# A recommendation network on one core: four tiles of 128 rows in turn, gates computed with rows on partitions, and a first cross layer that keeps the tile's rows as TensorE weights and streams fp32 rows of K0

### What does this kernel compute?

```python
target = item_table[item_id] + gelu(_ln(item_emb_d128 @ mm_w + mm_b, ...))      # (512, 128)
seq_emb = item_table[item_seq]                                                  # (512, 50, 128)
x = concat([t, seq_emb, t - seq_emb, t * seq_emb], -1)
scores = (relu(x @ aw1 + ab1) @ aw2 + ab2)[..., 0]                              # aw1: (512, 64)
weights = softmax(where(item_seq == 0, -1e9, scores), axis=1)
hist_feat = einsum('bs,bsd->bd', weights, seq_emb)
sparse = stack([like_feat, view_feat, item_id_feat, item_img_feat, hist_feat], axis=1)
z = mean(sparse, axis=-1)
w = sigmoid(relu(z @ se_w1 + se_b1) @ se_w2 + se_b2)
se = sparse * w[:, :, None]
vids = einsum('bfd,fde->bfe', se[:, :4], bil_W)
p = [vids[:, i] * se[:, j] for i in range(4) for j in range(i + 1, 5)]          # 10 products
dnn_in = concat([se.reshape(B, -1), stack(p, 1).reshape(B, -1)], axis=1)        # (512, 1920)
xc = dnn_in
for i in range(2):
    xc = dnn_in * (xc @ cross_K[i] + cross_bias[i]) + xc                        # cross_K: (2, 1920, 1920)
h = gelu(_ln(xc @ w1 + b1, ...)); h = gelu(_ln(h @ w2 + b2, ...))               # w1: (1920, 512), w2: (512, 256)
return sigmoid(h @ w3 + b3)[:, 0]
```

### What does the change do?

- The batch goes in four tiles of 128 rows, five chunks of ten sequence positions to a tile. GpSimd takes its indices straight from the loaded index tile, and the chunk loops are written out.
- Gates and products are made with rows on partitions: VectorE computes the gates with per-row scalars, the products of the known fields are made ahead without gates, and a tile's x0 (128 x 1920) is scaled by the gates and turned by 15 transposes.
- The first cross layer has the tile's x0 blocks as TensorE weights, and K0's rows move as plain fp32 in one pass, two matmuls of up to 512 columns to a "unit" (one k, one half of the columns), 120 units in all. No hi and lo of K0 is made. K0 is read once per tile through eleven slots of 512 KB.
- Five units stand between the parts of each chunk from chunk 5 on (75 units); 45 units follow the last chunk. The result (rows on partitions) is multiplied by x0, turned back (60 transposes) and split into hi and lo for layer 2, whose three passes stay as they are, as does the MLP.

```diff
-            def load_block(l, m, n, j):
-                sp.wait_ge(s_wl, n - 1)
-                sp.dma_start(w_raw[:, j, :].rearrange("p (k n) -> p k n", k=KT),
-                             K[l, :, :, bass.ds(m * P, P)]).then_inc(s_raw[j], 16)
...
+            for u in range(UNITS):
+                h, k = u // KT % 2, u % KT
+                if u >= SLOTS:
+                    sp.wait_ge(s_un, u - SLOTS + 1)
+                sp.dma_start(slots[u % SLOTS][:, 0:HALF_N[h]],
+                             K_ROWS[0, k, :, h * SLOT:h * SLOT + HALF_N[h]]).then_inc(s_kr[u % SLOTS], 16)
...
-                    for q in range(CW):
-                        nc.gpsimd.indirect_dma_start(
-                            seq[:, r, q // CH, q % CH, :], None, table,
-                            bass.IndirectOffsetOnAxis(ap=idx_g[:, r, q:q + 1], axis=0)).then_inc(s_rows[r], 16)
+            for n in range(NC):
+                if n >= RING:
+                    pool.wait_ge(s_slot, n - RING + 1)
+                t, s0 = n // CPT, n % CPT * CW
+                for q in range(CW):
+                    nc.gpsimd.indirect_dma_start(
+                        seq[n % RING][:, q, :], None, table,
+                        bass.IndirectOffsetOnAxis(ap=idx[:, t, s0 + q:s0 + q + 1], axis=0))\
+                        .then_inc(s_rows[n % RING], 16)
...
+            def half_done(i):
+                t, h = i // 2, i % 2
+                for j in range(2):
+                    if j:
+                        dve.wait_ge(s_un, KT * (i + 1))
+                    else:
+                        dve.wait_ge(s_acc, i + 1)
+                    b = 2 * h + j
+                    cols = x0b[t % 2][:, b * BANK:b * BANK + acc_width(b)]
+                    nc.vector.tensor_tensor(cols, pA[:, j * BANK:j * BANK + acc_width(b)], cols, ALU.mult)\
+                        .then_inc(s_x1b, 1)
...
-                    mm(acc, hi, x[:, gs, 0, k, :], start=(k == 0), stop=False)
-                    mm(acc, hi, x[:, gs, 1, k, :], start=False, stop=False)
-                    ins = mm(acc, lo, x[:, gs, 0, k, :], start=False, stop=(k == KT - 1))
...
+            def unit(u):
+                i, k = u // KT, u % KT
+                t, h = i // 2, i % 2
+                accs = [pA[:, j * BANK:j * BANK + acc_width(2 * h + j)] for j in range(2)]
...
+                pe.wait_ge(s_kr[u % SLOTS], 16 * (u // SLOTS + 1))
+                for j in range(2):
+                    ins = mm(accs[j], x0T[:, t, k, :], slots[u % SLOTS][:, j * BANK:j * BANK + acc_width(2 * h + j)],
+                             start=False, stop=(k == KT - 1))
...
+            for n in range(NC):
+                u, last = PER * (n - FIRST), n + 1 == NC
+                ends = n % CPT == CPT - 1
+                if n >= FIRST:
+                    for m in range(PER - 1):
+                        unit(u + m)
+                chunk_hidden(n)
+                if round_at(n) is not None:
+                    x1_turn(round_at(n), n)
+                if x0_at(n) is not None:
+                    unit(u + PER - 1)
+                    x0_turn(x0_at(n), n + 1, n)
+                if not ends:
+                    chunk_turn(n + 1)
+                if n >= FIRST and x0_at(n) is None:
+                    unit(u + PER - 1)
+                chunk_scores(n)
...
+                if n == FIRST - 1:
+                    x0_turn(0, n + 1, n + 1)
+                if ends and not last:
+                    chunk_turn(n + 1)
...
+            for u in range(POST, POST + MID):
+                unit(u)
+            x0_turn(NT - 1, NC, NC)
```

More of the change, by code:

```diff
@@ L55, in wait @@
     def wait(self, behind=0):
[L57 to L66, removed]
+        self.eng.wait_ge(self.sem, self.n - behind)
 def build(nc, a, ident_in, iota_in, out):
@@ L91, in build, with round_at, half_at, x0_at @@
     K2 = N2 // P
-    assert D == P and 2 * HID == P and B == 4 * P and S % 10 == 0 and NL == 2
-    assert KT % 2 == 1 and NW1 * W1K == KT and KT >= CPG + 5 and K2 == 2
-    L0B, L1, MLP0 = KT, 2 * KT, 3 * KT
+    assert D == P and 2 * HID == P and B == 4 * P and S % CW == 0 and NL == 2 and SE == 2
+    assert KT == 15 and NW1 * W1K == KT and K2 == 2 and NF == 5
+    MLP0 = KT
     ITEMS = MLP0 + NW1
+    HALF_N = (2 * BANK, TD - 2 * BANK)
+    UNITS = 2 * NT * KT
+    SLOTS = 11
+    SLOT = 2 * BANK
+    FIRST = CPT
+    PER = 5
+    POST = PER * (NC - FIRST)
+    assert POST % KT == 0
+    def round_at(n):
+        at = n - FIRST - 3
+        return 2 * (at // 3) + at % 3 if at >= 0 and at % 3 < 2 else None
+    def half_at(n):
+        at = n - FIRST - 2
+        return at // 3 if at >= 0 and at % 3 == 0 else None
+    def x0_at(n):
+        return n // CPT - 1 if n > FIRST and n % CPT == 0 else None
     R_CB, R_G1 = 0, NL * KT
@@ L120, in sem, with __init__, put @@
             return ctx.enter_context(nc.semaphore(name))
[L127 to L131, removed]
+        class Region:
+            def __init__(self, stack):
+                self.stack, self.used = stack, 0
+            def put(self, name, shape, dt=F32):
                 n = 1
@@ L148, in build @@
[L148 to L171, removed]
+                self.used += n
+                return sb(name, shape, dt, self.stack)
+            def fill(self, name, to):
+                assert to >= self.used, (name, self.used, to)
+                if to > self.used:
+                    self.put(name, [P, to - self.used])
@@ new lines, in build @@
+        TILE = KT * P
+        with ExitStack() as stack:
+            r = Region(stack)
+            emb = r.put("emb", [P, NT, D])
+            emb_t = r.put("emb_t", [P, NT, P])
+            img_hat = r.put("img_hat", [P, NT, D])
+            levels_i = r.put("levels_i", [LV, 2, B], I32)
+            levels_f = r.put("levels_f", [LV, 2, B])
+            vec_rows = r.put("vec_rows", [NR, P])
+            aw1 = r.put("aw1", [P, 4, HID])
+            mm_w = r.put("mm_w", [P, D])
+            cate = r.put("cate", [LV, D])
+            mm_b = r.put("mm_b", [1, D])
+            b_in = r.put("b_in", [LOW + 1, N1 + N2])
+            r.fill("fill_x0", 3 * TILE)
+            s_t = r.put("s_t", [P, CW * P])
+            act_h = r.put("act_h", [P, HALF_C])
+            r.fill("fill_x0_end", 4 * TILE)
@@ new lines, in build @@
+        with ExitStack() as stack:
+            x0T = sb("x0T", [P, NT, KT, P], F32, stack)
+        x2_hi = sb("x2_hi", [P, NT, KT, P], F32R)
+        with ExitStack() as stack:
+            r = Region(stack)
+            fields_t = r.put("fields_t", [P, NV, B])
+            one_hot = r.put("one_hot", [LV, 2, B])
+            masked = r.put("masked", [P, NT * S])
+            r.fill("fill_x1_0", 2 * TILE)
+            fv = [r.put("fv0", [P, 2, 2 * NV, D])]
+            r.fill("fill_x1_1", 4 * TILE)
+            fv.append(r.put("fv1", [P, 2, 2 * NV, D]))
+            r.fill("fill_x1_2", 6 * TILE)
+            seq = [r.put(f"seq{i}", [P, CW, D]) for i in range(3)]
+            r.fill("fill_x1_3", 8 * TILE)
@@ new lines, in build @@
+        with ExitStack() as stack:
+            hat1 = sb("hat1", [P, NT, N1], F32, stack)
+            h1_t = sb("h1_t", [P, K1, B], F32, stack)
+            hat2 = sb("hat2", [P, NT, N2], F32, stack)
+            h2_t = sb("h2_t", [P, K2, B], F32, stack)
+        x1 = sb("x1", [P, NT, 2, KT, P], F32R)
+        with ExitStack() as stack:
+            r = Region(stack)
+            seq += [r.put(f"seq{i}", [P, CW, D]) for i in range(3, RING)]
+            p_t = r.put("p_t", [P, CW * P])
+            x0b = [r.put(f"x0b{i}", [P, TD]) for i in range(2)]
+            r.fill("fill_x2_lo", 4 * TILE)
@@ new lines, in build, with units_under @@
+        x2_lo = sb("x2_lo", [P, NT, KT, P], F32R)
+        with ExitStack() as stack:
+            slots = [sb(f"k_slot{i}", [P, SLOT], F32, stack) for i in range(SLOTS)]
+        w_raw, w_hi, w_lo = [], [], []
+        for j in range(2):
+            w_raw.append(sb(f"w_raw{j}", [P, TILE]))
+            w_hi.append(sb(f"w_hi{j}", [P, TILE], F32R))
+            w_lo.append(sb(f"w_lo{j}", [P, TILE], F32R))
+        def units_under(which):
+            lo, hi = which * TILE, (which + 1) * TILE - 1
+            return 1 + max(u for u in range(UNITS) if lo // SLOT <= u % SLOTS <= hi // SLOT)
@@ L292, in build, with by_tile, acc_width, x1_part @@
         SMALL, LATE = [], []
[L296 to L306, removed]
+        def by_tile(x):
+            return x.rearrange("p (t n) -> p t n", t=NT)
+        def acc_width(b):
+            return min(BANK, TD - b * BANK)
+        def x1_part(h, r):
+            t, b = r // 4, r % 4
+            return x1[:, t, h, 4 * b:4 * b + acc_width(b) // P, :]
+        def turned_part(r):
+            return pM[:, 0:acc_width(r % 4)].rearrange("p (k n) -> p k n", n=P)
         def first_acc(t):
@@ new lines, in _ @@
+            chunk_copy(0)
+            level_rows()
+            for n in range(NC):
+                if round_at(n) is not None:
```

(219 more changed lines are left out.)

852 lines of the change are left out of this document (319 added, 533 removed).

### What does the profiler show before the change?

One profiled execution on the slowest core, in us unless ns is written; L12 is line 12 of the kernel. 1 busy time (PEld: TensorE's weight loads), 2 busy tenths in 40 slices (PEclk: granted clock), 3 DMA queues, 4 the chain that ended last, 5 costly groups with the idle time before them and its releaser, 6 DMA issues.

```text
span 632.2 us, 8670 instructions
## 1 busy us (share of the span) xinstructions
PE 549.5 (87%) x3111; PEld 455.1 (72%) x3111; DVE 348.4 (55%) x676; ACT 199.7 (32%) x284; POOL 221.2 (35%) x218
## 2 busy tenths in 40 slices
PE   2675766578878987889999999999999999999997
PEld 1443544355567866778899999988888888888885
DVE  1257473446765755666778566654555546463144
ACT  1431110011454653445454333322121313122214
POOL 6777777777877877760000000000000000000011
PEclk9998665665888887888989999999999999999998
DMA  4821122111344434552545666663333342312100
GB/s 95 212 51 50 50 51 54 49 51 50 101 111 110 109 104 109 138 142 63 149 136 154 187 184 179 178 182 87 85 103 107 80 123 63 112 63 86 51 0 1
DMA packets 99761, 63.38 MB, mean 100 GB/s; under 512 B 6273, under 2 KB 94529, under 8 KB 99737
## 3 DMA queue, kind: packets, MB, share of 16 engines
q1 hardware_dynamic: 93209, 49.68, 28.6%
q0 software_dynamic: 6528, 13.38, 8.1%
HBM read 63.04 MB, written 0.00 MB: 100 GB/s over the span
## 4 chain that ended last, share of the span: by engine, by line
PE 54%; POOL 31%; issue 10%; DMA 2%; DVE 2%; ACT 1%; POOLq 0%; SPq 0%; DVEq 0%; ACTq 0%
POOL seq L437 30%; PE pA L1098 15%; PE pA L1100 14%; PE pA L1099 14%; DMA seq<-in_L_rec_item_table,idx_g 2%; PE pT L1192 2%; PE pT L1194 2%; PE pT L1193 2%; PE pT L1022 1%; PE pH L1194 1%; PE pH L1192 1%; POOL id_rows L426 1%; PE pH L1193 1%; ACT weighed L481 0%; PE pT L1074 0%
## 5 line engine op out<-in xcount | busy, mean ns | idle before, releaser
L437 POOL DMA_INDIRECT seq<-in_L_rec_item_table,idx_g x200 | 212.4, 1062 | 61.0 <-issue 60.7
L492 ACT CAST w_hi<-w_raw 128x1920 fp32r<-128x1920 f32 (+1 forms) x50 | 88.2, 1766 | 187.4 <-PE pA L1100 164.5
L1098 PE MATMUL pA<-xd,w_hi 128*128 128x256 f32 x450 | 135.6, 301 | 0.0
L1099 PE MATMUL pA<-xd,w_hi 128*128 128x256 f32 x450 | 132.1, 294 | 0.0
L1100 PE MATMUL pA<-xd,w_lo 128*128 128x256 f32 x450 | 131.7, 293 | 0.0
L755 DVE TENSOR_TENSOR w_lo<-w_raw,w_hi 128x1920 fp32r<-128x1920 f32 (+1 forms) x50 | 105.8, 2115 | 41.9 <-ACT w_hi L492 41.9
L446 POOL TENSOR_TENSOR spread<-spread,minus_half 128x1 f32<-128x1 f32 x8 | 4.4, 550 | 340.2 <-DVE spread L962 340.2
L1098 PEld LDWEIGHTS pA<-xd,w_hi 128*128 128x128 f32 x450 | 91.9, 204 | 3.5 <-issue 3.5
L1099 PEld LDWEIGHTS pA<-xd,w_hi 128*128 128x128 f32 x450 | 91.8, 204 | 0.0
L1100 PEld LDWEIGHTS pA<-xd,w_lo 128*128 128x128 f32 x450 | 91.2, 203 | 0.0
L1098 PE MATMUL pA<-xe,w_hi 128*128 128x512 f32 x225 | 87.6, 390 | 0.0
(11 more groups left out here) (165 smaller groups left out, 615.5 us busy)
## 6 DMA issues: line engine op xcount, KB each, us to landing
w_raw<-in_L_rec_cross_K SPq DMA_DIRECT2D x45, 960.0 KB, 5.6
w_raw<-in_L_rec_w SPq DMA_DIRECT2D x5, 768.0 KB, 4.6
seq<-in_L_rec_item_table,idx_g POOLq DMA_INDIRECT x200, 2.6
w<-in_L_rec_w SPq DMA_DIRECT2D x1, 512.0 KB
emb<-in_r_item_emb_d SPq DMA_DIRECT2D x1, 256.0 KB
bil_w<-in_L_rec_bil_W SPq DMA_DIRECT2D x1, 256.0 KB
aw<-in_L_rec_aw SPq DMA_DIRECT2D x1, 128.0 KB
idx<-in_r_item_seq SPq DMA_DIRECT2D x1, 100.0 KB, 2.3
```

Source lines behind the costliest of these rows:

```text
L437: nc.gpsimd.indirect_dma_start(seq[:, r, q // CH, q % CH, :], None, table, bass.IndirectOffsetOnAxis(ap=idx_g[:, r, q:q + 1], axis=0)).the ...
L492: nc.scalar.copy(w_hi[:, j, 0:width], w_raw[:, j, 0:width]).then_inc(s_wh, 1)
L1098: mm(acc, hi, x[:, gs, 0, k, :], start=(k == 0), stop=False)
L1099: mm(acc, hi, x[:, gs, 1, k, :], start=False, stop=False)
```

### How long did it take before?

| | before |
|---|---|
| time, median of 3 (lowest to highest) | 628.96 us (628.38 to 630.47) |
| profiled execution, its own time / its span | 634.04 us / 632.2 us |
| TensorE busy / weight load busy | 549.5 us (87%) / 455.1 us (72%) |
| VectorE / ScalarE / GpSimd busy | 348.4 / 199.7 / 221.2 us |
| HBM read | 63.04 MB |
| chain that ended last, by engine | PE 54%, POOL 31%, issue 10%, DMA 2%, DVE 2%, ACT 1% |

### What happened to the run time?

The edit cost 1.5% of the run time.

| | before | after |
|---|---|---|
| time, median | 629.72 us (628.38 to 632.23, 4 runs) | 640.33 us (635.54 to 640.58, 4 runs) |
| ratio, with 95% interval | | 1.0151 [1.0100, 1.0202] |
| profiled execution, its own time / span | 634.04 / 632.2 us | 635.54 / 633.4 us |
| TensorE busy / weight load busy | 549.5 / 455.1 us | 565.3 / 372.9 us |
| VectorE / ScalarE / GpSimd busy | 348.4 / 199.7 / 221.2 us | 290.8 / 110.1 / 201.3 us |

The kernel became 1.5% slower where 7% faster was forecast. The profiled execution of the changed kernel is 5 us faster than its others, and that of the kernel before 4 us slower than its others, so the two profiles lie closer together than the times; the first experiment shows where those 5 us are.

A forecast was written before the change was run, and what follows sets the result against it. Gathers bound the old start; after the change TensorE would stay full. Units from 96 us, chunks 199 to 295, then 74 and 8: layer 2 at 377 instead of 420, so 43 us less: 586 us, between 574 and 606.

The forecast's parts named there:

- The price of the fp32 work: Layer 1 on TensorE: about 1.65 us a unit, 120 units about 198 us, where fp32r matmuls took 161 us.
- Units start at about 96 us: First tile: chunk 4's rows at about 76 us, then exposed softmax, gates and turning of x0; units at about 96 us.
- Fifteen chunks of 13.3 us, TensorE full and at clock 1.0, 199 us: Chunks with five units: 15 x (4.4 + 8.3 + 0.6 of turning) = 199 us, ending at 295 us.
- The last 45 units and their transposes, 82 us: Behind the last chunk: units 74 us, transposes and small waits 8; layer 2 starts at about 377 us.
- Layer 2 and the MLP as before: From layer 2's start to the end: no change in time against the kernel before.
- The way to the other side was the DMA: Loads of layer 1: slow arrival of K0's rows beside gathers starts layer 2 past 425 us; time 636 us.
- the 4% for "slower": Whole kernel: chance 0.04 that the change makes it slower by over 0.3%.
- The forecast's worst case of 180 GB/s: DMA in layer 1: at 180 GB/s in all, 59 MB of K0 and 13 MB of gathers need 400 us.

The follow-up runs named there:

- the first experiment: The changed kernel run once more with no edit, against the kernel before: 640.80 us, ratio 1.0170 [1.0132, 1.0207].

### Why was the prediction wrong?

The forecast was 586 us (574 to 606), 43 us faster; measured were 640.3 us, 1.5% slower. The step that failed worst is that fifteen chunks of gathered rows, each with five "units" of the first cross layer between its parts, would take 199 us with TensorE always busy and at full clock. They took 232.7 us. The main cause is that TensorE, which sets the pace there, waits at each tile's end for VectorE's serial chain of gates and x0 rows, and then works for some microseconds at half clock. Of the 232.7 us TensorE was idle for 14.8, and the low clock cost about 15 more (an estimate from its busy time and the granted clock in stretches of 0.5 us); the 203 us that are left are close to the forecast.

With the turned x0 of tile 0 used for tiles 1 and 2, so that TensorE does not wait for theirs, and VectorE's one-off work moved out of the first tile's way, the kernel took 614.6 us instead of 640.8, and the 15 chunks 211.2 us. At the start of layer 2 that is 27 of the 48 us between the forecast and a typical execution. About 3 of the 27 are transposes that this kernel leaves out and that the forecast had counted, so 24 are the waits, the low clock and the early work. The new layer 1 also costs more TensorE time than the old (about 197 us for 161), so that a stop is not hidden: with 104 of its 240 matmuls left out (81 us of work) the kernel took 582.2 us.

Point by point, with the times of a second run of the changed kernel (640.8 us):

- *The price of the fp32 work*: 1.65 us a unit and 13.3 us a chunk with five units were forecast. An undisturbed chunk took 13.24 us, four units of 1,024 columns 7.04 us, so 1.76 each, and four of the narrower ones 6.11, so 1.53 each, 1.64 on average. Right, but not by its own working: 1.8 ns for each of 960 columns is 1.73 us, not 1.65.
- *Units start at about 96 us*: wrong, the accumulators were opened at 112.2 us, +16. The step took chunk 4's rows at 76 us and 20 us for what follows. The first held (turned at 76.9 us); what follows took 35 us. It left out VectorE's one-off work in the first tile (constants 7 us, field sums 3.5 us), which stands in front of relus that TensorE waits for. With the constants and half of the field sums moved away, the start came forward by 5.0 us, and the time fell from 640.8 to 632.2 us. The other 11 us are the length of the chain itself: in that kernel chunk 4 was turned at 74.9 us, the rows of x0 were ready only at 99.8, and TensorE's part of the chain ran at half clock, which the forecast did not price.
- *Fifteen chunks of 13.3 us, TensorE full and at clock 1.0, 199 us*: wrong, and the largest miss. They took 232.7 us, +34. The chunks at the two tile boundaries took over 20 us each. With one of them freed, its chunk took 12.5 us for 23.6, and the time fell by 9.1 us; with both freed and the early work moved, the 15 chunks took 211.2 us, of which TensorE idled 5.0 and the low clock cost about 6.6. The forecast counted 0.6 us a chunk for turning and nothing for waiting, because it priced TensorE's work by sums and did not walk through VectorE's order at a tile's end: about 3 us of softmax rows, eight small dependent operations, then 16 for x0, all in front of the next relu.
- *The last 45 units and their transposes, 82 us*: 79.7 us in each profile. Right.
- *Layer 2 and the MLP as before*: 212.3 us before; 212.7 and 213.3 in the two profiles of the changed kernel. Right.
- *The way to the other side was the DMA*: wrong. The time did end on the other side, but not by this way. With only 11 of the 120 loads of K0's rows made (39.75 MB moved for 92.98) the kernel took 640.85 us, the same. The real way, waits at tile boundaries with a low clock behind them, was not named, and the 4% for "slower" was far too small.

The steps add up: 16 + 34 - 2 = 48 us at the start of layer 2, which began at 424.6 us where 377 was forecast. The forecast also took its stages from an execution of 634.0 us and then subtracted the gain from the median of 629.0; these 5 us and 1 us in layer 2 make the rest of the 54 us.

What stays open: of the 48 us, 24 are accounted for by the run with the two boundaries and the early work changed. The rest, also about 24, is 10 at the start (the first tile's chain, in which TensorE idles 11 us and works at half clock), 12 among the chunks (waits for the accumulators of 0.8 to 2.5 us and the low clock behind them), and the 3 of the transposes, less 2 at the end. No kernel was run that takes these away, and none separates the waits from the low clock behind them, so these are read from traces alone.

### What carries over to other kernels?

When work is moved between other engines' steps so that one engine is always full, price the points where it must wait for a serial chain of small operations, one by one, in each engine's own order: here a quiet chunk was forecast within 0.1 us, and two tile boundaries among 15 chunks, with the low clock behind them, took back about 18 of the 43 us. Count the slow stretch behind a stop with the stop: over the 15 chunks the two cost about the same, 15 us each. One-off preparation belongs in a stretch in which its engine idles and nobody waits behind it; here 7 us of it in front of one relu and 1.7 us in front of another cost the start 5 us. A precision that saves the splitting but makes the bound engine dearer (197 us for 161) leaves less slack to hide such waits in.

### What did the runs show of the hardware that had not been expected?

- Behind a wait of only 0.8 us TensorE's clock fell to half in one execution and not in the next: behind the same wait at 156 us, the granted clock was 0.50 (1.2 GHz) from 158 to 160 us and 1.00 again from 162 in one profile, and 1.00 (2.4 GHz) throughout in another; four units took 7.97 and 6.28 us. Over the 15 chunks such stretches made 232.7 us in one execution and 228.6 in the other, and the times of the kernel with the early work moved lay up to 9 us apart (625.3 to 634.5, mean clock 0.963 and 0.942). The Trainium skill, "TensorE: Matmul & The Clock Gate", section What's actually happening, says of a kernel's first matmuls that the number of those at the lower clock changes from run to run in the same kernel; these traces show the same in mid-kernel.
- With the DMA engines busy throughout, the two kernels moved data at different rates. From 18 to 26 us, while eleven loads of K0's rows of 4 KB a partition landed, the changed kernel moved 397 GB/s; the kernel before, whose blocks of K have rows of 512 bytes, moved 304 GB/s in the same stretch. The two mix other loads in, so the rows' share in the difference is not isolated. The forecast's worst case of 180 GB/s was far below what either stream did there.
- 53 MB more or less through the DMA beside 200 gathers moved the gathers' landing only from 2.5 to 2.9 us and the time not at all.
